# Last two of eight expert units: the down product as three f16 products of f16 halves, instead of one f32 product

## What was changed

For the last two units (6 and 7, the last two batch rows of the second mixture) ScalarE's ReLU writes the inner rows as f16, VectorE writes what is left over (max(up, 0) minus the f16 value) as a second f16 tile, and the down product becomes 12 f16 matmuls. The down weights, scaled by 16, are split the same way once, at ticks 52 to 62, by ScalarE and VectorE. The factor 16 is taken out in the gates of these units. GpSimd fills one more constant tile.

```diff
+W2_SCALE = 16.0
...
+    SPLIT = (U - 2, U - 1)
+    split_first = first[SPLIT[0]]
+    split_at = {52 + 3 * c: c for c in range(CH)}
...
+        w2_h = [[sb(f"w2_h{h}{c}", [P, E * D], F16) for c in range(CH)] for h in range(2)]
...
+        h_16 = sb("h_16", [P, 3, 2, FF], F16)
...
+            pool.wait_ge(consts, 26)
+            g.memset(pick16[:, :], 0.0).then_inc(picks, 1)
+            for k in range(2):
+                pool.wait_ge(picks, 1 + k)
+                g.memset(pick16[32 * k:32 * k + 1, :], W2_SCALE).then_inc(picks, 1)
+            pool.wait_ge(picks, 3)
...
+            def weight_down_hi(c):
+                act.wait_ge(w2_in[0], 16 * CH)
+                act.wait_ge(w2_in[1], 16 * CH)
+                s.activation(w2_h[0][c][:, :], w2_s[c][:, :], ACT.Copy, scale=W2_SCALE).then_inc(w2_hi, 1)
...
+                if u in SPLIT:
+                    s.activation(h_16[:, q % 3, 0, :], up_ps[q % 3][:, :], ACT.Relu).then_inc(e_hi, 1)
+                    return
                 s.activation(h_s[:, q % 3, :], up_ps[q % 3][:, :], ACT.Relu).then_inc(e_hi, 1)
...
+                if n in split_at:
+                    weight_down_hi(split_at[n])
...
+                if l:
+                    link(v.tensor_scalar(den[:, span(SPLIT[0]).start:NT], den[:, span(SPLIT[0]).start:NT], 1.0 / W2_SCALE, None, ALU.mult))
...
+            def weight_down_lo(c):
+                dve.wait_ge(w2_hi, c + 1)
+                v.scalar_tensor_tensor(out=w2_h[1][c][:, :], in0=w2_s[c][:, :], scalar=W2_SCALE, in1=w2_h[0][c][:, :],
+                                       op0=ALU.mult, op1=ALU.subtract).then_inc(w2_lo, 1)
+
+            def hidden_low(u, j):
+                q = first[u] + j
+                dve.wait_ge(e_hi, q + 1)
+                v.scalar_tensor_tensor(out=h_16[:, q % 3, 1, :], in0=up_ps[q % 3][:, :], scalar=0.0, in1=h_16[:, q % 3, 0, :],
+                                       op0=ALU.max, op1=ALU.subtract).then_inc(e_lo, 1)
...
-                    v.scalar_tensor_tensor(out=y_sb[u % 2][:, j, :], in0=b2_all[:, j * D:(j + 1) * D], scalar=W1_SCALE,
+                    v.scalar_tensor_tensor(out=y_sb[u % 2][:, j, :], in0=b2_all[:, j * D:(j + 1) * D],
+                                           scalar=W1_SCALE * (W2_SCALE if u in SPLIT else 1.0),
...
+                if n - 1 in split_at:
+                    weight_down_lo(split_at[n - 1])
                 if n - 1 in down_at:
                     expert_out(*down_at[n - 1])
+                if n - 2 in up_at and up_at[n - 2][0] in SPLIT:
+                    hidden_low(*up_at[n - 2])
...
+                if u in SPLIT:
+                    if q == split_first:
+                        pe.wait_ge(w2_lo, CH)
+                        pe.wait_ge(picks, 3)
+                    pe.wait_ge(e_lo, q - split_first + 1)
+                    for c in range(CH):
+                        h_hi, h_lo = (h_16[:, q % 3, h, c * P:(c + 1) * P] for h in range(2))
+                        w_hi, w_lo = (w2_h[h][c][:, bass.ds(e, D)] for h in range(2))
+                        mm(o[:, 0:D], h_hi, w_hi, start=(c == 0), stop=False, skip_group_check=True)
+                        mm(o[:, 0:D], h_hi, w_lo, start=False, stop=False, skip_group_check=True)
+                        r = mm(o[:, 0:D], h_lo, w_hi, start=False, stop=(j < E and c == CH - 1), skip_group_check=True)
+                    if j >= E:
+                        r = mm(o[:, 0:D], pick16[:, :], b2_s[:, bass.ds(e, D)], start=False, stop=True, skip_group_check=True)
+                    r.then_inc(e_down, 1)
+                    return
```

More of the change, by code:

```diff
@@ L168, in macaron @@
         pick2 = sb("pick2", [P, P], F16)
+        pick16 = sb("pick16", [P, P], F16)
         iota1 = sb("iota1", [P, P])
@@ L307, in macaron @@
         e_hi = sem("e_hi")
+        e_lo = sem("e_lo")
+        w2_hi = sem("w2_hi")
+        w2_lo = sem("w2_lo")
+        picks = sem("picks")
         e_down = sem("e_down")
```

## What the kernel has to compute

```python
def _L0_ffn_ref(x, W_router, b_router, W1, b1, W2, b2):
    logits = flat_x @ W_router + b_router
    top_vals, top_idx = jax.lax.top_k(logits, TOP_K)
    ...
    router_weights = jax.nn.softmax(sparse_logits, axis=-1)
    for e in range(NUM_EXPERTS):
        expert_mask = jnp.any(top_idx == e, axis=-1)
        h = jax.nn.relu(flat_x @ W1[e] + b1[e])
        y = h @ W2[e] + b2[e]
        final_output = final_output + y * (router_weights[:, e] * expert_mask)[:, None]
...
x = x + 0.5 * _L0_ffn_ref(_layernorm(x), ...)
x = x + _L0_attn_ref(_layernorm(x), Wqkv, bqkv, Wout, bout)
x = x + 0.5 * _L0_ffn_ref(_layernorm(x), ...)
```

## The kernel as it stood

| | |
|---|---|
| time, median of 3 runs | 289.69 us (288.24 to 290.86) |
| span of the profiled execution | 290.4 us |
| PE busy (matmul) | 256.8 us, 88% |
| PEld busy (weight load) | 237.0 us, 82% |
| DVE / ACT / POOL busy | 130.5 / 131.3 / 133.4 us (45 / 45 / 46%) |
| down product, L1161 | 960 passes, 133.2 us |
| up product, L1140 to L1142 | 480 matmuls each, 86.8 us each, overlapping each other |

### Profiler output for the unedited kernel

The page is one execution under the profiler, slowest core; times in us unless marked ns, Lnnn a source line. Parts: engine busy times, 40 slices in busy tenths (PEclk is TensorE's granted clock), DMA queues, the critical chain, the costliest instruction groups (busy, mean ns, idle before and its releaser), DMA issues.

```text
span 290.4 us, 8180 instructions
## 1 busy us (share of the span) xinstructions
PE 256.8 (88%) x2842; PEld 237.0 (82%) x2842; DVE 130.5 (45%) x603; ACT 131.3 (45%) x289; POOL 133.4 (46%) x165
## 2 busy tenths in 40 slices
PE   4699898899999999999999999999999999999000
PEld 4136898899978999799988999799999999999000
DVE  4658955546341279125762179224551141142420
ACT  4435663265457363654656353653653343332000
POOL 7365073556473540756146550755156530550550
PEclk9999999999999999999999999999999999999655
DMA  6995089842471227322292225422292384222220
GB/s 213 345 309 173 0 137 233 167 133 74 111 183 55 56 75 130 110 83 66 62 184 75 67 73 113 128 66 77 61 200 85 82 166 127 75 75 75 90 72 9
DMA packets 61787, 33.48 MB, mean 115 GB/s; under 512 B 33267, under 2 KB 57652, under 8 KB 61750
## 3 DMA queue, kind: packets, MB, share of 16 engines
q1 hardware_dynamic: 56454, 22.47, 32.1%
q0 software_dynamic: 4096, 8.40, 10.1%
q10 hardware_dynamic: 1200, 2.10, 2.2%
HBM read 10.54 MB, written 15.07 MB: 88 GB/s over the span
## 4 chain that ended last, share of the span: by engine, by line
PE 61%; DVE 11%; issue 8%; POOL 8%; DMA 6%; ACT 3%; POOLq 1%; SPq 0%; ACTq 0%
PE bank L1161 26%; PE bank L1140 6%; PE bank L1142 6%; PE bank L1141 6%; POOL back L528 5%; PE bank L1094 4%; DMA back<-y_rows,slot_i 3%; PE bank L1186 3%; DMA wqkv_top<-in_L_attn_Wqkv 3%; ACT w_raw L622 1%; PE bank L1067 1%; PE bank L1207 1%; PE bank L1201 1%; PE bank L1192 1%; PE bank L1199 1%
## 5 line engine op out<-in xcount | busy, mean ns | idle before, releaser
L1161 PE MATMUL bank<-w_s,h_s 128*128 128x128 f32 (+1 forms) x960 | 133.2, 282 | 2.7 <-DVE y_sb L874 2.6
L1161 PEld LDWEIGHTS bank<-w_s,h_s 128*128 128x128 f32 x960 | 116.9, 192 | 5.2 <-issue 4.6
L610 ACT ACTIVATE h_s<-bank 128x512 f32<-128x512 f32 x120 | 71.2, 593 | 77.9 <-PE bank L1142 74.2
L515 POOL DMA_INDIRECT x_rows<-x_s,slot_i x64 | 64.1, 1001 | 77.8 <-issue 69.5
L528 POOL DMA_INDIRECT back<-y_rows,slot_i x64 | 60.9, 952 | 68.0 <-issue 39.1
L1140 PE MATMUL bank<-xT,w_s 128*128 128x128 f16 x480 | 86.8, 219 | 0.1
L1142 PE MATMUL bank<-xT,w_s 128*128 128x128 f16 x480 | 86.8, 219 | 0.0
L1141 PE MATMUL bank<-xT,w_s 128*128 128x128 f16 x480 | 86.8, 219 | 0.0
L1140 PEld LDWEIGHTS bank<-xT,w_s 128*128 128x128 f16 (+1 forms) x480 | 47.8, 100 | 2.2 <-issue 1.2
L1141 PEld LDWEIGHTS bank<-xT,w_s 128*128 128x128 f16 (+1 forms) x480 | 46.9, 98 | 2.0 <-issue 1.3
L1142 PEld LDWEIGHTS bank<-xT,w_s 128*128 128x128 f16 (+1 forms) x480 | 46.9, 98 | 0.0
(11 more groups left out here) (126 smaller groups left out, 233.1 us busy)
## 6 DMA issues: line engine op xcount, KB each, us to landing
y_rows<-y_sb SPq DMA_DIRECT2D x56, 128.0 KB, 1.9
w_raw<-in_L_ffn_W ACTq DMA_DIRECT2D x2, 1024.0 KB, 7.5
w_s<-in_L_ffn_W SPq DMA_DIRECT2D x8, 256.0 KB, 5.3
x_rows<-nought SPq DMA_DIRECT2D x2, 960.0 KB, 8.6
res<-in_L_attn_x SPq DMA_DIRECT2D x4, 256.0 KB, 7.4
x_rows<-x_s,slot_i POOLq DMA_INDIRECT x64, 2.3
back<-y_rows,slot_i POOLq DMA_INDIRECT x64, 2.5
out<-res SPq DMA_DIRECT2D x3, 256.0 KB, 2.2
```

Of the source, the lines that this page charges most:

```text
L515: g.indirect_dma_start(x_rows[u % ROOMS], bass.IndirectOffsetOnAxis(ap=slot_i[:, l, c, t:t + 1], axis=0), x_s[:, t, :, :].rearrange("p h d ...
L610: s.activation(h_s[:, q % 3, :], up_ps[q % 3][:, :], ACT.Relu).then_inc(e_hi, 1)
L1161: r = mm(o[:, 0:D], h_s[:, q % 3, c * P:(c + 1) * P], w2_s[c][:, bass.ds(e, D)], start=(c == 0), stop=(u > 0 and j < E and c == CH - 1), s ...
```

## A guess before measuring

The prediction took TensorE, with gapless matmuls, to bound the last two units: 289.7 - 8.4 (cheaper down products) + 1.8 (waits at weighted sums) + 0.4 (weight split) = 283.5 us, range 281.3 to 286.3.

## On the chip

Slower: a run takes 1.0% more time than it did.

The changed kernel took 293.15 us (median of 14 runs, 290.86 to 296.59) against 289.92 us for the kernel before (14 runs, 287.53 to 294.47). The ratio is 1.0104, with a 95% interval from 1.0067 to 1.0141: about 1% slower.

What follows compares the result with a forecast made beforehand.

Steps and rivals of the forecast that it cites:

- In the last two units TensorE bounds the kernel, 1.62 us a tile, and 12 f16 matmuls replace 0.95 us by 0.67: Units 6 and 7: gapless TensorE matmuls set the tile time; the f16 down product was priced like the up product, 0.67 us.
- That saves 0.28 us in all 30 tiles, all of it on the path: Last two units: the cheaper down product removes 0.28 us a tile, 8.4 us over 30 tiles, all on the path.
- VectorE's chain of ReLU, copy and low half fits beside TensorE, except in a weighted sum, 0.9 us per unit: Last two units: the chain fits with 0.8 us to spare; a weighted sum makes TensorE wait 0.9 us per unit, 1.8 in all.
- The split of the weights costs 0.4 us, since VectorE and ScalarE are half busy there: Down-weight split: eight operations of about 1.1 us where VectorE and ScalarE are about half busy; 0.4 us allowed.
- The tail keeps its length: After the last tile: last copy, store, eight gathers and weighted sums start earlier and take as long as before.
- The strongest way to the slower side, VectorE late at every tile, 296 us: Last two units: VectorE's in-order chain delays TensorE 0.5 us a tile, 15 us against 8.4 gained; any slower result had chance 0.03.

## Review

### Why the prediction was wrong

The forecast was 283.5 us, 2% faster; the kernel became 1% slower, 293.15 against 289.92 us. The main cause is TensorE's register arithmetic. In the last two units the f16 down product reads eight weight tiles where the f32 one read four, and in run-time tiles (8 to 14 of a unit, whose expert is known only at run time) each of them needs a register operation in TensorE's own instruction stream. While the up and down products of neighbouring tiles both work that way, 19 of these operations bound the tile: 2.3 us, where its 25 matmuls need 1.39. With the down weights at fixed places, and all else as in the changed kernel, the last two units fell from 48.9 to 40.9 us (48.3 in the kernel before) and the kernel to 284.81 us. So the register operations cost 8.0 us and ate the whole gain of 7.4 us. With the split of the weights moved to ticks where it costs nothing, the kernel was 0.5% slower than before (290.72 us, ratio 1.0050, 1.0013 to 1.0087). The larger part of the slowdown is the split at its own ticks: alone, with every product in f32, it made the kernel 0.8% slower (ratio 1.0081, 1.0041 to 1.0121).

Point by point:

- *In the last two units TensorE bounds the kernel, 1.62 us a tile, and 12 f16 matmuls replace 0.95 us by 0.67.* Right for the tiles with fixed experts: they took 1.34 us in place of 1.62. The Trainium skill, "TensorE: Matmul & The Clock Gate", section "Wait — 56ns, not 53.3ns?", gives 56 ns from matmul to matmul for 128 columns on a warm array; the timelines here agree.
- *That saves 0.28 us in all 30 tiles, all of it on the path.* This is the step that failed. It held for the 16 tiles with fixed experts; most run-time tiles became longer, 2.3 us in place of 1.67, and the last two units 0.65 us longer in all. The price was read off the up product of a run-time tile, whose matmuls do start 56 ns apart, but only because its register operations had been done ahead. In the kernel before, a run-time tile has 15 of them, which take 1.8 to 1.9 us, beside 1.67 us of matmuls; they were ahead of their weight loads by 0.8, 0.6, 0.4, 0.2 and 0.1 us in tiles 8 to 12, a lead that shrank from tile to tile and was just used up, and tile 12 took 1.76 us. With 19 operations and 1.39 us of matmuls, 0.06 us were left at every one of these tiles.
- *What a register operation costs.* Removing four of the 19 in a tile, by letting two of the three products read at one address, shortened the distance between down products from 2.37 to 1.88 us, 0.12 us for each. Giving four matmuls a fixed address while all register operations stayed changed nothing (2.33 against 2.34 us from copy to copy). The trace shows 32 ns for each, but their starts lie 0.11 us apart, so a sum over durations would have missed most of it. The Trainium skill, "Perfetto Trace Analysis", section "Sequencer Loop", says that engine instructions are pushed into a queue and that control instructions are executed by the sequencer in microcode; the trace agrees: register operations run up to 0.8 us ahead of the weight loads that they serve, and once that lead is used up a load starts 0.06 us behind its register operation. The section gives no price for one.
- *VectorE's chain of ReLU, copy and low half fits beside TensorE, except in a weighted sum, 0.9 us per unit.* The mechanism was right, the size about double: with the down weights at fixed places tiles 8 to 12 of unit 6 took 7.41 us against the 6.95 of their matmuls, 0.46 us in the unit. In the changed kernel it comes on top of the register work only in tile 8 (1.86 us); later tiles are so long that VectorE waits for TensorE.
- *The split of the weights costs 0.4 us, since VectorE and ScalarE are half busy there.* This term was mis-sized almost six times: ratio 1.0081 is 2.3 us. The eight operations took what was estimated (1.05 us on ScalarE, 1.2 us on VectorE), but the busy share was an average. The last of VectorE's four stood in its order just behind a gather that it waits for until 80 us, and just before the copy that frees a bank for TensorE. The gap on TensorE grew from 0.20 to 2.43 us: 1.13 us by this operation and 0.95 us because the gather, too, came later. Behind the gap the granted clock was at the lower of its two levels, 1.2 GHz, for 3.4 us. Moved to other ticks, the same operations cost nothing (ratio 1.0009, 0.9971 to 1.0046).
- *The tail keeps its length.* Right: from the last copy to the end it is 21.7 us in both kernels.
- *The strongest way to the slower side, VectorE late at every tile, 296 us.* It did not happen; tiles with fixed experts ran at 1.34 us. That the kernel became slower was given a chance of 0.03, and the sum that led to it holds no register operations, and the split only as a term of 0.4 us.

The parts add up: the whole change with the split moved to other ticks was 0.50% slower than before, and its last two units were 0.72 us longer; with the split's own 0.8% that is 1.3%, beside 1.04% measured, inside the intervals.

What was not tried is whether one weight tile for all eight parts would need fewer register operations. That the gather lands later goes with the early split: from the start of its last GpSimd instruction to VectorE's first weighted sum it was 3.4 to 4.2 us in all five kernels with the split there, and 2.5 to 3.0 us in the three without. By which way the split delays it is not shown.

### What to carry to other kernels

When a product with register-addressed operands is made cheaper by cutting it into more matmuls, count the distinct addresses as well as the matmuls: each is an operation in TensorE's instruction stream, about 0.12 us here when the stream is the limit, whatever the trace shows as its duration. A stretch that runs at full rate may live on a lead: compare the start of each register operation with the weight load that it serves, and see whether the distance shrinks from tile to tile. Before placing one-time work on a half-idle in-order engine, look at which wait and which release stand on both sides of the slot, not at its busy share.

### What the runs showed of the hardware

- A register operation shown with 32 ns cost about 0.12 us of TensorE's time where its instruction stream was the limit (2.37 us a tile with 19 of them, 1.88 us with 15, at 25 matmuls in both).
- Register operations run ahead of the weight loads that they serve, and the lead can be used up: 0.8, 0.6, 0.4, 0.2 and 0.1 us over five tiles with 15 register operations and 1.67 us of matmuls each.
- Where the register operations bound the tile, a matmul whose moving operand has a register address cost no more than one with a fixed address: 2.34 against 2.33 us a tile with 4 of 25 exchanged.
- A gap on TensorE of 2.43 us in the changed kernel, 2.65 us with the split alone and 2.40 us with the third product at a fixed place came each time with 3.4 us at a granted clock of 1.2 GHz, which began at the gap's end or up to 1.3 us behind it. With the same split and a gap of 1.93 us (down weights at fixed places) or 1.96 us (one address for two products) the clock stayed at 2.4 GHz. From the copy of tile 7 to that of tile 12 of unit 1, the stretch was 2.5 to 2.7 us longer than before in the first three kernels, and 1.3 to 1.4 us in the other two.
- The last GpSimd instruction of the gather in unit 1 took 1.18 to 1.33 us in the five kernels with the split beside it, and 0.94 or 0.95 us in the three without.
